# Routed experts: dense products over all tokens, or tiles of rows sorted by expert

### Which function is being tuned?

```python
scores = sigmoid(xt @ gate.T)
_, sel = top_k(scores + expert_bias, 2)
routed = xt[token_idx] * scores_sorted[:, None]      # two rows a token, sorted by expert
xb = routed.astype(bfloat16)
for e in range(8):
    h = silu(xb @ w1[e].T) * (xb @ w3[e].T)          # 512 -> 256
    out_r += where(expert_ids == e, h @ w2[e].T, 0)  # 256 -> 512
out = (silu(xt @ shared_w1.T) * (xt @ shared_w3.T)) @ shared_w2.T
out = out.at[token_idx].add(out_r)
```

### What does the change do?

The token groups keep the gate, the choice of two experts and the shared expert. The two weighted bf16 rows of each token, with the number of the result row behind them, are scattered by GpSimd with indirect DMAs into a DRAM buffer that has a region of 2048 rows for each expert; places come from running counts that TensorE makes with a matrix of ones. Early in the kernel this buffer is filled with blank rows whose result number is out of bounds. After the four groups a loop runs over 39 tiles of 128 sorted rows (the most that can be needed): a tile is loaded, turned, multiplied by the weights of its expert (their column address, and the tile's number, are read from a table in SBUF), turned again, multiplied by w2, and its rows are scattered to a DRAM buffer of results. At the end the results are loaded, the two of a token are summed on TensorE and added to `x`, and all outputs are stored. The state of group 0 is kept in DRAM meanwhile. The logits are made with the tokens as the stationary operand and eight columns moving. The expert weights lie by expert in SBUF, and several semaphores are merged to make room.

```diff
+ROW = 516
+REGION = 2048
+SORTED_ROWS = 8 * REGION + 8 * P
+NOWHERE = 1 << 20
...
+            def blank_rows(k):
+                n = SORTED_ROWS // P // 8
+                act.dma_start(dram["sorted"].rearrange("(p r) c -> p r c", p=P)[:, n * k:n * k + n, :],
+                              blank[:, :].unsqueeze(1).to_broadcast([P, n, ROW])).then_inc(T["blank_out"], 16)
...
             for i in range(CHUNKS):
+                if 1 <= i <= 8:
+                    blank_rows(i - 1)
...
+    TILES = (2 * GROUPS * TT * P - E) // P + E
...
 # SyncE
+            sp.wait_ge(s["scattered"], 16 * 2 * TT * GROUPS)
+            sp.wait_ge(s["table_done"], 1)
+            for j in range(TILES):
+                if j >= 4:
+                    sp.wait_ge(s["xt_copied"], j - 3)
+                tile = sp.value_load(of_tile[0:1, 1, j:j + 1], min_val=0, max_val=SORTED_ROWS // P - 1)
+                sp.dma_start(xr[j % 4], dram["sorted"][bass.ds(tile * P, P), :]).then_inc(row_in[j % 4], 16)
+            for i in range(3):
+                sp.wait_ge(y_out[i], 16 * len(range(i, TILES, 3)))
+            for g in range(GROUPS):
+                sp.dma_start(results[g], dram["results"].rearrange("(g t p k) d -> g p t k d", g=GROUPS, t=TT, k=2)[g]).then_inc(row_in[g], 16)
+            for n in range(GROUPS * TT):
+                g, t = divmod(n, TT)
+                sp.wait_ge(s["final_done"], n + 1)
+                sp.dma_start(dram["out"][n], (kept_x if g == 0 else X[g])[:, t, :]).then_inc(s["res_out"], 16)
...
 # GpSimd
+            def scatter(g, i):
+                t, k = divmod(i, 2)
...
+                if i == 0:
+                    pool.wait_ge(s["placed"], g + 1)
+                pool.wait_ge(s["row_done"], g * 2 * TT + i + 1)
+                pool.indirect_dma_start(out=dram["sorted"][:, :],
+                                        out_offset=bass.IndirectOffsetOnAxis(ap=place_i[:, k, t:t + 1], axis=0),
+                                        in_=routed[:, i, :], in_offset=None).then_inc(s["scattered"], 16)
...
+                for t in range(TT):
+                    z_rest(g, t)
                 if g + 2 < GROUPS:
                     first.divide(pool, g + 2)
-                    for t in range(TT):
-                        first.norm.rsqrt(pool, g + 2, t)
+                for i in range(2 * TT):
+                    scatter(g, i)
+                    if g + 2 < GROUPS and i >= TT:
+                        first.norm.rsqrt(pool, g + 2, i - TT)
+
+            for j in range(TILES):
+                pool.wait_ge(s["ey_copied"], j + 1)
+                pool.indirect_dma_start(out=dram["results"][:, :],
+                                        out_offset=bass.IndirectOffsetOnAxis(ap=goes_to[:, j % 8:j % 8 + 1], axis=0),
+                                        in_=yr[j % 3], in_offset=None,
+                                        bounds_check=2 * GROUPS * TT * P - 1, oob_is_err=False).then_inc(y_out[j % 3], 16)
...
 # VectorE
+            def experts(g):
+                route(g)
+                shared_hidden(g, 0)
+                places(g)
...
+                if g + 2 < GROUPS:
+                    for t in range(TT):
+                        first.first_x(dve, g + 2, t)
+                        if t > 0:
+                            first.bn(dve, g + 2, t - 1)
+                    first.bn(dve, g + 2, TT - 1)
+                    for t in range(TT):
+                        first.norm.aggregate(dve, g + 2, t)
                 for t in range(TT):
-                    dve.wait_ge(s["ey_done"], EY * g + UNITS + t)
+                    dve.wait_ge(s["sy_done"], g * TT + t + 1)
                     dve.scalar_tensor_tensor(out=X[g][:, t, :], in0=y_ps[t][:, :], scalar=g_ffn(1), in1=X[g][:, t, :],
                                              op0=ALU.mult, op1=ALU.add).then_inc(s["res_done"], 1)
+                if g + 2 < GROUPS:
+                    for t in range(TT):
+                        first.normal(dve, g + 2, t)
+
+            def rows_turned(j):
+                dve.wait_ge(s["xt_done"], j + 1)
+                dve.tensor_copy(goes_to[:, j % 8:j % 8 + 1], xr[j % 4].bitcast(I32)[:, N // 2:N // 2 + 1])
+                dve.tensor_copy(xT[j % 2], xT_ps[j % 2]).then_inc(s["xt_copied"], 1)
+
+            def hidden(j):
+                dve.wait_ge(s["esilu_done"], j + 1)
+                if j >= 2:
+                    dve.wait_ge(s["ht_done"], j - 1)
+                dve.tensor_tensor(eh[j % 2], e_ps[j % 2][:, 256:512], sg[j % 2][:, 0:256], ALU.mult).then_inc(s["eh_done"], 1)
+
+            def hidden_turned(j):
+                dve.wait_ge(s["ht_done"], j + 1)
...
+                dve.tensor_copy(hT[j % 2], hT_ps[j % 2]).then_inc(s["ht_copied"], 1)
...
+            for j in range(TILES + 2):
+                if j < TILES:
+                    rows_turned(j)
+                if j >= 2:
+                    hidden_turned(j - 2)
+                if 1 <= j <= TILES:
+                    hidden(j - 1)
+            final()
...
 # TensorE
+            def sorted_tiles():
+                pe.wait_ge(s["res_done"], GROUPS * TT)
+                pe.wait_ge(s["table_done"], 1)
+                at = {}
+                for i in range(TILES + 3):
+                    if i >= 3:
+                        tile_out(i - 3, at[i - 3])
+                    if i < TILES:
+                        at[i] = pe.value_load(of_tile[0:1, 0, i:i + 1], min_val=0, max_val=(E - 1) * EXPERT)
+                        tile_turned(i)
+                    if 1 <= i <= TILES:
+                        tile_hidden(i - 1, at[i - 1])
+                    if 2 <= i < TILES + 2:
+                        tile_hidden_turned(i - 2)
...
+            def tile_hidden(j, at):
+                pe.wait_ge(s["xt_copied"], j + 1)
+                if j >= 2:
+                    pe.wait_ge(s["eh_done"], j - 1)
+                for k in range(CT):
+                    ins = pe.matmul(e_ps[j % 2][:, :], xT[j % 2][:, k, :], T["experts"][:, bass.ds(at + 512 * k, 512)], start=(k == 0), stop=(k == CT - 1))
+                ins.then_inc(s["ab_done"], 1)
...
 # ScalarE
             def probs(g, u):
+                if u == 0 and g > 0:
+                    act.wait_ge(s["scattered"], 16 * 2 * TT * g)
...
+            def tile_silu(j):
+                act.wait_ge(s["ab_done"], j + 1)
+                if j >= 2:
+                    act.wait_ge(s["eh_done"], j - 1)
+                act.activation(sg[j % 2][:, 0:256], e_ps[j % 2][:, 0:256], ACT.Silu).then_inc(s["esilu_done"], 1)
+
+            def tile_result(j):
+                act.wait_ge(s["ey_done"], j + 1)
+                if j >= 3:
+                    act.wait_ge(y_out[j % 3], 16 * (j // 3))
+                act.activation(yr[j % 3], r_ps[j % 2][:, :], ACT.Copy).then_inc(s["ey_copied"], 1)
```

More of the change, by code:

```diff
@@ L582, in channel_attention_block @@
         vt_in = [sem(f"vt_in{i}") for i in range(2)]
-        staged_in = [sem(f"staged_in{i}") for i in range(3)]
+        staged_in = sem("staged_in")
         ones_ready = sem("stack_constants_ready")
@@ L657, in _ @@
             load_vt(1)
-            for k, n in enumerate(staged):
-                stage(n, k)
+            for n in staged:
+                stage(n)
             maxima(0)
@@ L1009, in tokens_block @@
         hf = [sb(f"hidden{i}", [P, N], F32) for i in range(2)]
[L1010 to L1013, removed]
+        both_probs = sb("probs", [P, 4 * ROW], F32)
+        four = lambda i: both_probs[:, N * i:N * (i + 1)].rearrange("p (j k) -> p j k", j=4)
+        pr, prT = [four(0), four(1)], [four(2), four(3)]
         top = [sb(f"max{i}", [P, 4], F32) for i in range(2)]
@@ L1051, in tokens_block @@
         ea_ps = [bank[6], bank[5]]
-        w_ps = bank[4]
         y_ps = bank[0:4]
-        wt_ps = w_ps[0:3 * E, :].bitcast(BF16)
-        w_rows = pr[1][0:3 * E, :, :].bitcast(BF16).rearrange("r t n -> r (t n)")[:, 0:N]
-        lT = pr[0][0:E, :, :].rearrange("e t n -> e (t n)")
+        logit_ps, rank_ps = bank[3], bank[4]
         oT = lambda b: Z[:, b, :]
+        routed = both_probs[:, :].bitcast(BF16).rearrange("p (i c) -> p i c", c=ROW)
+        routed_number = both_probs[:, :].rearrange("p (i c) -> p i c", c=ROW // 2).bitcast(I32)[:, :, N // 2:ROW // 2]
+        dead = [T[n][:, :, :].rearrange("p a c -> p (a c)") for n in ("w1T", "w2T", "w3T")]
+        xr = [dead[0][:, ROW * i:ROW * (i + 1)] for i in range(4)]
+        after = 4 * ROW
+        xT = [dead[0][:, after + N * i:after + N * (i + 1)].rearrange("p (k n) -> p k n", k=CT) for i in range(2)]
+        eh = [dead[0][:, after + 2 * N + 256 * i:after + 2 * N + 256 * (i + 1)] for i in range(2)]
+        hT = [dead[0][:, after + 3 * N + 256 * i:after + 3 * N + 256 * (i + 1)].rearrange("p (h n) -> p h n", h=HT) for i in range(2)]
+        yr = [dead[1][:, N * i:N * (i + 1)] for i in range(3)]
+        kept_x = dead[1][:, 3 * N:11 * N].bitcast(F32).rearrange("p (t d) -> p t d", t=TT)
+        goes_to = sb("goes_to", [P, 8], I32)
```

(150 more changed lines are left out.)

277 lines of the change are left out of this document (120 added, 157 removed).

### What does the profiler show before the change?

One profiled execution on the slowest core, in us unless ns is written; L12 is line 12 of the kernel. 1 busy time (PEld: TensorE's weight loads), 2 busy tenths in 40 slices (PEclk: granted clock), 3 DMA queues, 4 the chain that ended last, 5 costly groups with the idle time before them and its releaser, 6 DMA issues.

```text
span 1211.7 us, 19715 instructions
## 1 busy us (share of the span) xinstructions
PE 1080.5 (89%) x7554; PEld 457.3 (38%) x7554; DVE 907.7 (75%) x1227; ACT 620.6 (51%) x1031; POOL 442.2 (36%) x654
## 2 busy tenths in 40 slices
PE   6798769999999997869899999899998999976798
PEld 3344412222222221234444344544345443444343
DVE  8989599999899995626688477895587864658565
ACT  6799528888788885923244222442224423233311
POOL 5502327776855772106244120352102530014100
PEclk9899959999999997989999999999999999986699
DMA  5030045646546668071001410102501010010000
GB/s 178 10 96 1 11 155 154 174 126 184 144 158 160 164 137 188 29 159 13 11 19 33 95 24 13 43 19 68 72 1 53 19 35 1 1 44 10 1 1 35
DMA packets 80659, 85.99 MB, mean 71 GB/s; under 512 B 15398, under 2 KB 60726, under 8 KB 80566
## 3 DMA queue, kind: packets, MB, share of 16 engines
q1 hardware_dynamic: 63398, 57.99, 17.6%
q0 software_dynamic: 17168, 26.75, 9.3%
HBM read 65.17 MB, written 25.70 MB: 75 GB/s over the span
## 4 chain that ended last, share of the span: by engine, by line
PE 40%; DVE 10%; issue 2%; ACT 2%; POOL 1%; DMA 1%; SPq 0%; DVEq 0%; POOLq 0%; ACTq 0%
PE bank L1454 8%; PE bank L1479 6%; PE bank L1564 6%; PE bank L1633 4%; PE bank L1638 4%; PE bank L1580 3%; DVE masked L1221 2%; PE bank L1490 2%; PE bank L1584 2%; PE bank L1505 2%; DVE den L1233 1%; DVE probs_t L1239 1%; PE bank L1518 1%; DVE z_t_lo L1363 1%; PE bank L1611 1%
## 5 line engine op out<-in xcount | busy, mean ns | idle before, releaser
L731 DVE TENSOR_REDUCE maxima<-score_ps 128x2 f32<-128x1024 f32 x256 | 298.6, 1222 | 43.1 <-PE score_ps L764 42.8
L829 ACT ACTIVATE exp<-score_t_ps 128x512 f32<-128x512 f32 x512 | 278.4, 598 | 58.5 <-PE score_t_ps L782 47.6
L797 PE MATMUL mix_ps<-exp,v_t 128*32 128x256 f32 x2048 | 175.6, 416 | 10.8 <-ACT mixed L843 10.6
L1143 POOL TENSOR_TENSOR masked<-masked,max 128x512 f32<-128x512 f32 x64 | 66.6, 1041 | 212.9 <-DVE max L1228 212.9
L764 PE MATMUL score_ps<-k_stack,q_stack 48*128 48x512 f16 x512 | 105.2, 407 | 22.4 <-DMA k_stack<-pieces_dram 15.2
L1735 ACT ACTIVATE silu<-bank 128x512 f32<-128x512 f32 x72 | 43.0, 597 | 158.7 <-PE bank L1633 154.1
L782 PE MATMUL score_t_ps<-q_stack,k_stack 49*128 49x512 f16 x512 | 103.1, 398 | 3.7 <-ACT exp L829 0.9
L797 PEld LDWEIGHTS mix_ps<-exp,v_t 128*32 128x32 f32 x2048 | 56.8, 149 | 112.4 <-issue 53.4
L1677 ACT ACTIVATE silu<-bank 128x512 f32<-128x512 f32 x44 | 26.2, 596 | 118.7 <-PE bank L1454 118.7
L1374 DVE TENSOR_TENSOR hidden<-bank,silu 128x512 bf16<-128x512 f32 x64 | 44.1, 689 | 55.3 <-PE bank L1638 42.4
L1454 PE MATMUL bank<-z_t_hi,w1T 128*128 128x512 f16 x176 | 69.0, 392 | 13.8 <-DVE silu L1199 12.3
(11 more groups left out here) (204 smaller groups left out, 2030.5 us busy)
## 6 DMA issues: line engine op xcount, KB each, us to landing
mix_dram<-mixed SPq DMA_DIRECT2D x32, 256.0 KB, 2.5
pieces_dram<-tile_rows POOLq DMA_DIRECT2D x28, 256.0 KB, 2.8
q_stack<-pieces_dram SPq DMA_DIRECT2D x64, 96.0 KB, 2.3
k_stack<-pieces_dram SPq DMA_DIRECT2D x64, 96.0 KB, 2.3
experts<-in_e_w POOLq DMA_DIRECT2D x24, 256.0 KB, 6.4
v_t<-in_ctx_v SPq DMA_DIRECT2D x16, 256.0 KB, 3.9
v_ctx<-in_ctx SPq DMA_DIRECT2D x4, 1024.0 KB, 5.2
k_t<-in_ctx_t SPq DMA_DIRECT2D x16, 256.0 KB, 3.1
```

What stands on the lines that cost most here:

```text
L731: dve.tensor_reduce(both, sps[s % 2][:, :, :], AX, ALU.max).then_inc(s_used, 1)
L797: ins = pe.matmul(mix_ps[32 * j:32 * j + 2 * R, cols], vt[b % 2][:, t, :, 4 * (g % 2) + j], ex[2 * t + j % 2][:, j // 2, cols], start=(r = ...
L829: act.activation(ex[s][:, a, :], stp[u % BANKS][:, :], ACT.Exp, scale=0.25).then_inc(st_used, 1)
L1143: pool.tensor_tensor(m[:, :, :], m[:, :, :], top[u % 2][:, :].unsqueeze(2).to_broadcast([P, 4, P]), ALU.subtract).then_inc(s["shifted"], 1)
```

### What were the times without the change?

| | |
|---|---|
| median of 3 runs | 1210.46 us |
| the profiled execution: its own time | 1213.44 us |
| its span | 1211.7 us |
| TensorE busy | 1080.5 us (89%) |
| VectorE busy | 907.7 us (75%) |
| ScalarE busy | 620.6 us (51%) |
| GpSimd busy | 442.2 us (36%) |
| DMA traffic | 85.99 MB, mean 71 GB/s |

### Did it help?

Change in run time: +1.5%.

The changed kernel takes 1228.2 us (median of 4 runs, 1225.17 to 1230.17) against 1209.66 us before: the ratio is 1.015, 95% interval 1.0124 to 1.0177. It is slower by 18.5 us. The forecast was 1122 us.

A forecast was written before the change was run, and what follows sets the result against it. The prediction took TensorE to bound the kernel in the routed experts. It summed 1210 - 304 - 12 + 156 + 8 + 28 + 30 = 1116 us, with some contention at the start 1122 us, range 1075 to 1185.

The forecast's parts named there:

- The removed products: Routed experts in four groups: 768 matmuls at 380 ns plus broadcasts at 384 ns leave the path, 304 us less.
- the wide gate product: Gate in the token groups: its wide product on TensorE goes as well, 12 us less in the sum.
- The work bared between groups: Three group transitions: VectorE and GpSimd work under the experts is bared, 10 us each, 30 us more.
- the rival that scatters and routing ate the gain: Between groups: the next probabilities wait for eight scatters, counted within the 30 us of transitions; no chance of its own.
- lower bound of 2.9 us a tile: Tile loop: six matmuls 2.3 us plus six transposes 0.6 us; 4.0 us a tile taken, 156 us.
- the two things that were feared to serialise a tile: Tile loop: indirect stores or register reads make a tile about 7.5 us, kernel 1255 us; slower had chance 0.08.
- The way back: Kernel end: 4 MB of results come back in some 22 us, with the last stores 28 us.
- The blanks: Kernel start: blanking 18 MB lies largely beside idle queues; some contention at the start raises 1116 to 1122 us.

### Why was the prediction wrong?

The forecast was 1122 us, faster; the kernel became slower, 1228.2 us against 1209.66 us. The main cause: the dense expert products that the change removes were priced at 304 us and held only 187 to 196 us, and leaving them out frees only 146 us of the kernel's time, because other work lay under them. The tile loop and the way back of the results cost 140 us in their place, and that uses up nearly all of it. What turns the rest into a loss is that the blanking transfers at the start hold up small loads: the first group begins 17.7 us later. With the blanks kept clear of those loads, and nothing else changed, the kernel took 1203.75 us, beside 1209.95 us of the kernel before (0.7% less by the means), so this collision decides on which side of the old kernel the new one ends.

**The removed products, put at 304 us: the step that failed.** The forecast multiplied 800 matmuls and broadcasts by their mean length of 0.38 us. Successive matmuls overlap: in the kernel before one starts about 0.215 us after the other, and four take 1.03 us. With four more dense experts in each of the four groups the kernel took 1307.2 us in one run against 1209.4 us, 6.1 us an expert and group; by the two profiled spans it is 5.9 us. The 32 there were hold 187 to 196 us. The figure was open to reading beforehand: the trace gave 64 of these matmuls 16.5 us of busy time, not 64 x 0.38 = 24.3 us. The Trainium skill, page "TensorE: Matmul & The Clock Gate", section "Step-by-step: what each phase is for", says that the drain of one matmul overlaps the fill of the next, so that a stream is spaced by its columns alone. The trace agrees, with 0.215 us for 512 columns.

The 12 us that were put on the wide gate product did not come back either: in the first group the gate takes TensorE 5.2 us before the change and 4.3 us after it, about 4 us in four groups (an estimate).

**The work bared between groups, put at 30 us.** With the dense products alone left out of the kernel before, it took 1063.55 us in one run against 1209.4 us. So 187 to 196 us of products bring back 146 us (150 us between the profiled spans), and 37 to 50 us of other work lay under them: mainly the loads, division and norms of the group after next. The groups show it: the first two, which have a group after next, become shorter by 31.9 and 30.6 us, the last two by 43.9 and 44.9 us. The forecast named the right work, and its size was somewhat low. It blamed the scatters as well, and they add little: the four groups take 459.3 us in the changed kernel and 454.4 us with the products merely left out. That speaks against the rival that scatters and routing ate the gain.

Even its lower bound of 2.9 us a tile was too high, by the same multiplication: it counted six matmuls as 2.3 us, and in the loop four take 1.03 us and two 0.60 us. So one slip made both the old path and the new one too dear, and part of the error cancelled by luck. An indirect store took GpSimd 0.98 us and landed in 3.2 us; only the last of them is on the path that ended last. Of the two things that were feared to serialise a tile, TensorE's read of an address from SBUF did cost time: with constant addresses a tile takes 2.19 us and the kernel 1209.44 us in one run, 18.8 us less. The fear was right in kind, but its 7.5 us a tile was far too much. (Its 137 us on top of 1122 us would give 1259 us, not the 1255 us that the forecast states.)

**The way back, put at 28 us.** The end took 25.4 us, so the size was right, in part by luck: the forecast gave 22 us to four loads of results and 6 us to the rest. The loads, issued side by side, were in after about 13.6 us (1199.2 to 1212.8 us), and the last sums and stores took 10.6 us.

**The blanks, put at 6 us with other contention.** The forecast looked at how busy the queues were, not at who waits for what on them. The decoding of the weights sends its scalers to DRAM and back in small loads, and VectorE needs them; behind the blanks it waited 8.9 us for the scalers and 15.2 us for the scales, whose loads landed in 17.9 us and not 2.8 us. The Trainium skill, page "DMA: Bandwidth & Descriptors", section "Issuing engines are not separate DMA queues", says that transfers begun by different engines run on the same 16 DMA engines and interleave. The trace agrees: the blanks were issued by ScalarE, the scales by SyncE, and beside the blanks the scales were held up all the same. With none issued in the four chunks of that exchange the loads landed in 2.6 us and the first group began 22 us earlier, with the same 18 MB written.

The corrected account, between the two profiled executions: 1213.44 us before, 17.7 us for the later first group, 146.4 us less in the groups and 140.4 us more behind them give 1225.1 us; the profiled execution after took 1225.17 us. This only adds up what the two traces show. The check from outside is the 146 us that leaving out the products alone saved.

What stays open: how the 37 to 50 us of bared work divide between late loads and the chain of norms was read from the trace, and not tried. Whether the small loads lost their time in the DMA engines or already in their issue, which took SyncE 4.2 us at the median and not 0.66 us, was not separated.

### What carries over to other kernels?

Price a removed stream of matmuls by the distance of their starts, or by the busy time of the group, never by count times mean length; and a stage by what is left when it is gone, since the work that hides under it comes to light. Before bulk transfers are put into an idle stretch, look for small loads in it that an engine waits for. A smaller count of operations wins only if the price of the new path (here 140 us) is below what the removal of the old one really frees (here 146 us).

### What did the runs show of the hardware that was not expected?

- In the run that issued eight transfers of 2.2 MB right after each other, the issue held the issuing engine: the first took ScalarE 0.42 us, the second 2.5 us, the third 10.1 us and the last five 52.6 us together, and ScalarE was idle for 56.1 us. Issued one by one between chunks of work they took 0.38 us each.
- Beside such bulk writes small loads on another engine's queue were late too: three loads of 44 KB on SyncE landed in 17.9 us and not 2.8 us, and their issue took 4.2 us at the median and not 0.66 us.
- An indirect store of 128 rows of 1 KB cost GpSimd 0.98 us and landed about as fast (3.2 us) as a plain store of that size (2.8 us).
- Reading one address from SBUF, with the addresses made from it, cost TensorE about 0.55 us in a tile of 2.74 us.
